# An adaLN block with segmented attention on one core: the transfers of the row maxima are issued by ScalarE instead of the sync engine

## What was changed

The sync engine's `maxima` goes, with both of its calls in a step. Behind the copy into mT, `max_evac` on ScalarE now waits for that copy's own semaphore and for the earlier transfers of the same i, and issues the two transfers itself. Destinations, sizes and semaphores stay.

```diff
@@ sync engine
-            def maxima(pair, u, i):
-
-                wait_apart(sp, mT_evac, 2 * pair + i + 1, settled)
-                wait_apart(sp, m_in[i], 32 * pair, settled)
-                for a in range(2):
-                    row = STACK + a * NG
-                    sp.dma_start(QS[row:row + NG, u, :, :, i * P:(i + 1) * P].rearrange("g j k q -> g (j k) q"),
-                                 mT[0:NG * HEADS, a, :]).then_inc(m_in[i], 16)
-
...
-                if on(p):
-                    maxima(p, u, 1)
                 a = (u + 3) % RING
                 if on(p + 3):
                     for n in range(2):
                         stacks(p + 3, a, n)
...
-                if on(p + 1):
-                    maxima(p + 1, (u + 1) % RING, 0)
@@ ScalarE
-            def max_evac(p, i):
+            def max_evac(p, u, i):
                 act.wait_ge(mT_done, 2 * p + i + 1)
                 wait(act, m_in[1 - i], 32 * (p + i))
                 nc.scalar.activation(mT[0:NG * HEADS, :, :].rearrange("p a q -> p (a q)"),
                                      maxT.bitcast(BF16), ACT.Copy).then_inc(mT_evac, 1)
+                act.wait_ge(mT_evac, 2 * p + i + 1)
+                wait(act, m_in[i], 32 * p)
+                for a in range(2):
+                    row = STACK + a * NG
+                    act.dma_start(QS[row:row + NG, u, :, :, i * P:(i + 1) * P].rearrange("g j k q -> g (j k) q"),
+                                  mT[0:NG * HEADS, a, :]).then_inc(m_in[i], 16)
...
                     if t == 4 and on(p):
-                        max_evac(p, 1)
+                        max_evac(p, u, 1)
...
                     if t == 9 and on(p + 1):
-                        max_evac(p + 1, 0)
+                        max_evac(p + 1, (u + 1) % RING, 0)
```

## The program it belongs to

```python
h = layernorm(x) * (1 + ca) + sa
q, k, v = (split_heads_and_segments(h @ W + b) for W, b in (q, k, v weights))
out = softmax(q @ k.T / 4) @ v                      # own segment
kd, vd = k[:, :, :, ::4, :], v[:, :, :, ::4, :]
for off in (1, 2):
    for sign in (-1, 1):                            # four neighbours, where they exist
        out += 0.25 * softmax(q @ kd[neighbour].T / 4) @ vd[neighbour]
x = x + ga * (out @ Wo + bo)
h = layernorm(x) * (1 + cb) + sb
# experts: 8 of rank 64, the two of highest logit, weights by softmax of the two
u, v = h @ Wu[e], h @ Wv[e]
x = x + gb * sum(w[e] * (silu(u) * v) @ Wo[e])
```

## Baseline

| | |
|---|---|
| time, median of 3 runs | 2679.14 us (2677.61 to 2682.89) |
| the profiled execution's own time | 2678.1 us |
| its span in the profile | 2675.3 us |
| TensorE busy (PE) | 2538.4 us, 95% |
| VectorE busy (DVE) | 2083.2 us, 78% |
| ScalarE busy (ACT) | 1654.7 us, 62% |
| GpSimd busy (POOL) | 1223.8 us, 46% |
| mean granted TensorE clock | 0.94 |

### Profiler output for the unedited kernel

One profiled execution on the slowest core, in us unless ns is written; L12 is line 12 of the kernel. 1 busy time (PEld: TensorE's weight loads), 2 busy tenths in 40 slices (PEclk: granted clock), 3 DMA queues, 4 the chain that ended last, 5 costly groups with the idle time before them and its releaser, 6 DMA issues.

```text
span 2675.3 us, 78212 instructions
## 1 busy us (share of the span) xinstructions
PE 2538.4 (95%) x25064; PEld 2268.4 (85%) x25064; DVE 2083.2 (78%) x5469; ACT 1654.7 (62%) x3575; POOL 1223.8 (46%) x1232
## 2 busy tenths in 40 slices
PE   3499999999999999999999999999999999999997
PEld 3489888888988888988988888888988888898886
DVE  4358887887878788787878878788887878878884
ACT  3356666656656566665756656566665656666653
POOL 3235544544544454453544544454553544445432
PEclk9669998989989899998989989899998989989998
DMA  5554455445435355445535535445544535544510
GB/s 112 72 88 71 83 89 83 81 81 92 78 75 95 64 85 97 68 83 89 79 72 97 85 63 97 72 84 90 83 81 81 93 59 93 96 65 84 89 38 23
DMA packets 226899, 214.60 MB, mean 80 GB/s; under 512 B 47392, under 2 KB 218024, under 8 KB 226480
## 3 DMA queue, kind: packets, MB, share of 16 engines
q1 hardware_dynamic: 226480, 209.26, 46.7%
HBM read 80.90 MB, written 22.37 MB: 39 GB/s over the span
## 4 chain that ended last, share of the span: by engine, by line
PE 92%; issue 2%; DMA 1%; DVE 1%; SPq 1%; POOL 1%; ACT 1%; POOLq 0%; DVEq 0%; ACTq 0%
PE ps_o L668 18%; PE ps_d L461 13%; PE ps_d L462 11%; PE ps_d L463 11%; PE ps_o L679 6%; PE ps_s L648 5%; PE ps_m L633 5%; PE ps_s L650 4%; PE ps_m L635 4%; PE ps_d L535 3%; PE ps_d L593 2%; PE ps_o L686 2%; PE ps_o L672 2%; PE ps_d L585 1%; PE ps_d L501 1%
## 5 line engine op out<-in xcount | busy, mean ns | idle before, releaser
L1008 DVE TENSOR_REDUCE mx<-ps_m 128x16 f32<-128x512 f32 x1024 | 700.1, 685 | 82.4 <-PE ps_m L635 79.0
L797 ACT ACTIVATE probs<-ps_s 128x512 f32<-128x512 f32 x1024 | 595.1, 593 | 164.8 <-PE ps_s L650 161.8
L668 PE MATMUL ps_o<-v_blk,probs 128*128 128x68 f32 x4096 | 686.1, 287 | 1.7 <-DVE o_grp L1026 0.9
L668 PEld LDWEIGHTS ps_o<-v_blk,probs 128*128 128x128 f32 x4096 | 580.1, 201 | 2.4 <-issue 1.1
L633 PE MATMUL ps_m<-KS,QS 96*128 96x128 bf16 x2048 | 355.9, 227 | 27.7 <-ACT KD L779 26.1
L648 PE MATMUL ps_s<-QS,KS 106*128 106x128 bf16 x2048 | 358.9, 229 | 8.2 <-DMA QS<-mT 8.2
L635 PE MATMUL ps_m<-KD,QS 96*128 96x128 bf16 x2048 | 351.8, 225 | 0.0
L650 PE MATMUL ps_s<-QS,KD 106*128 106x128 bf16 x2048 | 351.0, 225 | 0.0
L1237 POOL TENSOR_TENSOR s_act<-s_act,wexp 128x512 f32<-128x512 f32 x128 | 133.7, 1044 | 471.7 <-DVE wexp L1091 275.4
L648 PEld LDWEIGHTS ps_s<-QS,KS 106*128 106x128 bf16 x2048 | 193.4, 101 | 101.1 <-issue 81.6
L1026 DVE TENSOR_TENSOR o_grp<-ps_o,rsum 128x320 f32<-128x320 f32 x512 | 251.7, 492 | 17.6
(11 more groups left out here) (137 smaller groups left out, 6704.9 us busy)
## 6 DMA issues: line engine op xcount, KB each, us to landing
QS<-parts SPq DMA_DIRECT2D x384, 128.0 KB, 4.6
KS<-parts SPq DMA_DIRECT2D x384, 128.0 KB, 6.6
gates<-g_scr SPq DMA_DIRECT2D x64, 384.0 KB, 3.7
v_dil<-v_scr SPq DMA_DIRECT2D x256, 68.0 KB
x_in<-in_L_attn_x_dram SPq DMA_DIRECT2D x64, 256.0 KB, 3.8
x_res<-in_L_attn_x_dram SPq DMA_DIRECT2D x64, 256.0 KB, 2.6
out_dram<-x_res SPq DMA_DIRECT2D x64, 256.0 KB, 5.0
QS<-mT SPq DMA_DIRECT2D x256, 20.0 KB
```

The costliest lines, as they stand in the source:

```text
L668: mm = nc.tensor.matmul(bank[:, at:at + 4 * VW], pr[:, 1, :], v_blk[:, i, k * HP + j, :, :].rearrange("p g w -> p (g w)"), start=True, sto ...
L797: nc.scalar.activation(probs[:, t % PROBS, :, :, :].rearrange("p k n q -> p (k n q)"), ps_s[t % 2][:, :], ACT.Exp).then_inc(exp_done, 1)
L1008: nc.vector.tensor_reduce(mx[:, i, j, :, :].rearrange("p k s -> p (k s)"), ps_m[t % 2][:, :].rearrange("p (s n) -> p s n", n=ND), AX_X, AL ...
```

## Forecast, written ahead of the run

TensorE was taken to bound the kernel, with 92% of the chain; losses of 0.41, 0.85 and about 0.2 us made 1.46 us for each of 64 pairs, 93 us, or 2772 us, less some clock: 2768 us, range 2700 to 2815.

## On the chip

New time over old: 1.0583, so slower.

The changed kernel took 2834.9 us (2822.11 to 2848.32) against 2678.38 us beside it: 156.5 us more, a ratio of 1.0583 (95% interval 1.0528 to 1.0638). That is 2.45 us for each of the 64 pairs. The profiled execution took 2848.32 us, with a span of 2846.3 us, 171.0 us above that of before; it was the longest of the four.

What follows compares the result with a forecast made beforehand.

Steps and rivals of the forecast that it cites:

- the first place: ScalarE's stream in slot 4: copy to own_sb slips 0.91 us, to 1202.04 where TensorE wanted it at 1201.63; 0.41 us lost.
- the second place: ScalarE's stream in slot 9: no gap between, so the copy moves from 1210.47 to 1212.22 against 1211.37; 0.85 us lost.
- The length of the standstill: ScalarE's stream: two issues of 0.79 us plus 0.17 us before the first, an estimated 1.75 us, twice a pair.
- No gain from the landing: TensorE's wait for the maxima's transfers: 8.2 us once in the whole run, so landing them earlier gives almost nothing back.
- a later idle gap of 0.84 us: ScalarE's timeline after the issues in slot 4: idle time said to absorb part of the delay before the own_sb copy.
- Another 0.2 us a pair: Gating path behind slot 9's delayed copy (modulated copy, then logits): already just late, should add about 0.2 us.
- The clock: TensorE's granted clock, 0.95 in the steady part: slightly higher after pauses, taking the forecast from 2772 to 2768 us.
- The strongest way to the other side: ScalarE's issues under 0.4 us each, delay within copies' 0.5 to 0.9 us lead: 2672 to 2679 us; within 0.2% 0.10.

## Looking back

### Why the prediction was right in its direction and wrong in its size

The forecast was a slower kernel, 2768 us in a range of 2700 to 2815. The kernel took 2834.9 us, 156.5 us more than the kernel before where 89 were forecast.

In what follows, a step of the pipeline works one pair in 16 slots, the first place is ScalarE's copy of the maxima of i = 1 in slot 4 of a step, the second place that of i = 0 in slot 9; the slots' lengths are means over some 46 steps of each profiled execution.

**The main cause.** Each pair of transfer issues stops ScalarE's ordered stream, and the work behind it reaches TensorE and VectorE late. That standstill alone accounts for the measured loss: with every transfer left with the sync engine, and ScalarE kept busy for 1.75 us behind the same two copies, the kernel took 2836.68 us, a ratio of 1.0586 (1.0558 to 1.0615) beside the change's 1.0583 (1.0528 to 1.0638). By the two intervals, a second queue, the freed sync engine and earlier stack transfers are left with no more than some 17 us either way.

**The length of the standstill: right.** The estimate was 1.75 us, from 0.79 us an issue on the sync engine and 0.17 us between the copy's end and the first issue. On ScalarE a pair of issues took 1.56 and 1.53 us, about 0.77 each, and it stood still for 1.77 and 1.73 us. The 0.17 us was put at the wrong end: the first issue began 0.03 us behind the copy (1016.69, 1016.72), and 0.18 us passed between the end of the issues (1018.28) and the next activation (1018.46). The Trainium skill, "DMA: Bandwidth & Descriptors", section "Issuing engines are not separate DMA queues", says that initiating transfers on several engines saves only the sequencer's time to initiate them. The traces agree: that time is what was moved, 1.56 us a pair of issues, from an engine with slack to one without.

**No gain from the landing: right.** TensorE's wait for these transfers was 8.2 us before and 6.3 us after, in one wait near the start.

**The first place: the step that failed.** The prediction followed only ScalarE's copy of the own-segment products (own_sb), let a later idle gap of 0.84 us absorb half of the delay, and priced the place at 0.41 us a pair. But the gap stands behind another piece of ScalarE's work in the same stream, the high part of the attention output (oT_hi), which is therefore late in full. VectorE waits for it before it normalises the attention products (o_grp), and TensorE waits for that. In the kernel before, ScalarE's timeline and then VectorE's (the gap of 0.84 us ends at 1199.55, behind the first row):

```profile
1198.11 0.60 ACT L858 ACTIVATE oT_hi<-ps_d 128x512 fp32r<-128x512 f32 x1
...
1198.74 0.69 DVE L1113 TENSOR_TENSOR oT_lo<-ps_d,oT_hi 128x512 fp32r<-128x512 f32 x1 [0.90 <-ACT oT_hi L858]
```

The chain in the changed kernel, VectorE's timeline and then TensorE's:

```profile
1020.09 0.69 DVE L1106 TENSOR_TENSOR oT_lo<-ps_d,oT_hi 128x512 fp32r<-128x512 f32 x1 [2.61 <-ACT oT_hi L851]
1020.70 0.27 DVE L1016 RECIPROCAL rsum<-ps_o 128x20 f32<-128x20 f32 x1
1021.01 0.49 DVE L1019 TENSOR_TENSOR o_grp<-ps_o,rsum 128x320 f32<-128x320 f32 x1
```

```profile
1021.56 0.66 PE L655 MATMUL ps_o<-v_blk,probs 128*128 128x68 f32 x4 [0.58 <-DVE o_grp L1019]
...
1022.05 0.28 PE L673 MATMUL ps_o<-ident,own_sb 128*128 128x128 f32 x1
```

VectorE sat idle for 2.61 us and not 0.90, and TensorE's slot 6 grew by 0.83 us, from 2.46 to 3.29, which is 0.42 more than the price of the place. The copy that the prediction had named was not waited for here at all: the last row has no idle time.

**A term that was missing: VectorE's lateness put it behind GpSimd, 0.61 us a pair in slot 9 and 0.13 in slot 8.** VectorE's next operations slid behind the start of GpSimd's splitting of the queries and keys. The prediction followed no path through VectorE at all, and so put this at nothing. In the changed kernel, VectorE's timeline and then GpSimd's:

```profile
1022.01 1.83 DVE L974 TENSOR_SCALAR x_in<-x_in,mv,rs 128x256 f32<-128x256 f32 x2
...
1025.07 1.23 DVE L1040 TENSOR_TENSOR x_res<-x_res,xn 128x512 f32<-128x512 f32 x1
```

```profile
1021.22 1.16 POOL L1207 TENSOR_TENSOR parts<-qk,parts 128x512 bf16<-128x512 f32 x1
1022.52 1.16 POOL L1203 TENSOR_TENSOR qk<-qk,parts 128x512 f32<-128x512 f32 x1
...
1024.58 1.16 POOL L1207 TENSOR_TENSOR parts<-qk,parts 128x512 bf16<-128x512 f32 x1
```

The two operations that normalise the input rows (x_in) took 1.83 us where they take 0.73 in the kernel before; they end at 1023.84, just behind GpSimd's at 1023.68. Over the run their mean went from 430 to 928 ns, and that of the residual's sum from 754 to 1188 ns, 92 us of VectorE's time in all. GpSimd's own products (qk) stayed at 1164 and 1160 ns, and those of parts fell from 1313 to 1166 ns: in the kernel before it was GpSimd that started second beside the residual's sum, and its operation that was long. VectorE's timeline and then GpSimd's, of the kernel before:

```profile
1204.10 0.75 DVE L1047 TENSOR_TENSOR x_res<-x_res,xn 128x512 f32<-128x512 f32 x1
...
1204.41 1.48 POOL L1214 TENSOR_TENSOR parts<-qk,parts 128x512 bf16<-128x512 f32 x1
```

So at the residual's sum the two engines met already, and what the change turned round is who comes second. VectorE's operations that read PSUM did not change (the maxima's reduction 685 and 684 ns, the o_grp product 492 and 492). The Trainium skill, "SBUF — State Buffer", section "Who interferes with whom", says that a VectorE instruction with two SBUF inputs, or in a two-port mode, contends with a GpSimd instruction that reads SBUF, and that the second to issue blocks fully. The trace agrees in which operations are stretched, and in that the later of two is (1.48 us for GpSimd's in the kernel before, 1.23 us for VectorE's residual sum in the changed one); that the cause is this port, no run isolates from another cause that needs the same overlap.

That VectorE's work on the input rows in slot 6 costs slot 9 its 0.61 us is shown: with it moved to slot 10 of the changed kernel, each of its operations took 414 ns, and slot 9 returned to 1.96 us. That it is the lengthening, and not the work as such, is an estimate: with the work moved, VectorE idled for 1.10 us before its next product, so that the 0.73 us that the two operations take unstretched would have fitted in.

```profile
1016.33 0.69 DVE L1037 TENSOR_TENSOR xn<-ps_d,gates 128x512 f32<-128x512 f32 x1 [1.10 <-PE ps_d L450]
```

It is worth less to the whole than to its slots: the time fell by 19.5 us, to 2815.45, where slots 8 and 9 gave back 0.78 us a step, and the wait in slot 10 grew by 0.31 us. The same move in the kernel before left it at 2687.75 us against 2678.88 (ratio 1.0022, 1.0002 to 1.0043), so it is no gain of its own.

**The second place: right when alone.** The prediction had 0.85 us a pair for the copy of own-segment products; with only this pair of issues moved, slot 10 grew by 0.94 us. In the full change it grew by 0.61, as TensorE already came late. Another 0.2 us a pair had been put on what follows that copy, the modulated rows and the logits; in the steps whose clock stayed up, slot 11 took 3.80 us and not 3.74, 0.06 us more.

**The clock: the wrong way on balance.** The prediction let a higher granted clock after pauses give a little back. In slots 0 to 3 it did rise, from a mean of 0.83 to 0.86, and slots 0, 1 and 3 gave back 0.30 us a step; no run isolates why. But in slots 11 and 12 it fell from 1.00 to 0.89. The windows of the changed kernel around slots 10 to 12 of one step, and of the kernel before in the like place (from the left: window, length, busy time of PE, PEld, DVE, ACT and POOL, granted clock, DMA share, GB/s):

```profile
1242.40:1244.80 2.40, 1.71 (x17) 1.56 (x18) 2.37 (x6) 0.98 (x3) 0.34 (x1) 1.00 1.15 120
1244.80:1248.60 3.80, 3.80 (x32) 3.26 (x31) 2.40 (x8) 3.73 (x9) 1.85 (x2) 0.79 1.15 148
1248.60:1251.00 2.40, 2.40 (x16) 1.70 (x15) 1.28 (x9) 1.21 (x4) 1.81 (x3) 0.62 0.56 164
```

```profile
1209.00:1211.40 2.40, 2.40 (x34) 2.12 (x32) 2.37 (x7) 1.56 (x4) 0.00 (x0) 1.00 1.16 120
1211.40:1215.20 3.80, 3.80 (x37) 3.09 (x35) 2.94 (x9) 3.73 (x9) 2.28 (x2) 1.00 1.20 125
```

Behind a stretch in which TensorE was busy 1.71 of 2.40 us, the granted clock was 0.79 and then 0.62 of 2.4 GHz, a mixture of its two levels, 2.4 and 1.2; before, with TensorE busy throughout, it stayed at 1.00. In the changed kernel slot 11 took about 3.8 us in 25 of 46 steps and 4.7 to 5.2 in the other 21; in the kernel before it was 3.74 in every one. Slots 11 and 12 together grew by 0.78 us, most of it this. It goes with the pause in slot 10: with only the issues of the second place moved, slot 11 was as long in 14 of 47 steps, and with only those of the first place moved, where slot 10 has no pause, in none. The Trainium skill, "TensorE: Matmul & The Clock Gate", section "What's actually happening", says that the throttled state is the default and activity releases it, so that idling costs clock and does not earn it. The rows around slots 10 to 12 agree.

**The sum.** The slots' growth, 0.83 + 0.13 + 0.61 + 0.61 for the waits and 0.78 - 0.30 in the slots where the clock changed, is 2.66 us a step, 170 us in 64, against 171 us between the two profiled spans (156.5 between the medians). The forecast had 1.46 us. Of the difference, 0.42 is the chain in slot 6, 0.74 VectorE's longer operations in slots 8 and 9, and about 0.5 the clock; against it the second place came out 0.44 cheaper, at 0.61 where 0.85 and 0.2 behind it had been put. The two places add up with a little to spare: moving the issues of the first place alone cost 87 us, those of the second alone 84, together 171 where both at once cost 156.

**The strongest way to the other side**, no loss at all because an issue costs ScalarE under 0.4 us, did not come: an issue took about 0.77.

### What to carry to other kernels

The issue of a transfer is work of the engine that issues it, 0.75 to 0.79 us here for 80 rows of 256 bytes, and belongs on an engine whose stream has nothing urgent behind it; that ScalarE is busy for only 62% of the span says nothing of the two places where it stands. When an engine is made to stand still, list every result that it still owes in that slot, not only the one with the least slack in the trace, and follow each through the engines that hand it on: an idle gap absorbs nothing for the work in front of it. To test such a cause, hold the engine for the measured time with work that nothing waits for: here it separated standing still from everything that moving the transfers also changed.

### What the runs showed of the hardware that was not expected

Holding ScalarE with copies of constants for 2.24 us twice a pair and not 1.75 took the cost from 158 to 288 us: 0.49 us more, 63 us over the 128 places, cost 131 us. Each further delay fell on TensorE in full (slots 6 and 10 each grew by another 0.48 us), and the lower clock came on top (mean granted clock 0.909, against 0.933 with 1.75 us and 0.94 in the kernel before). In the changed kernel, where TensorE paused for some 0.4 to 0.6 us at a time (26.4 us in 63 waits for own_sb, 38.9 us in 62 for o_grp), the lower level appeared in slot 11 in 21 of 46 steps. Two VectorE operations doubled or grew by half in time because they came late enough to start behind GpSimd's; in the kernel before, where VectorE's residual sum started first, it was GpSimd's operation that was the longer, by 0.3 us.
